# Between two attentions: image-wise normalisation, a weight fold from transposed weights, and a spread in a score slot

**Trace summary.** How to read it: one execution, slowest core, us unless ns; L and a number is a source line. 1 busy time by engine, 2 the same in 40 slices (tenths; PEclk the granted TensorE clock), 3 DMA queues, 4 the chain that set the end, 5 groups by cost and what they waited for, 6 DMA issues and landing times.

```text
span 436.8 us, 5625 instructions
## 1 busy us (share of the span) xinstructions
PE 396.6 (91%) x1919; PEld 313.2 (72%) x1919; DVE 321.9 (74%) x706; ACT 300.1 (69%) x579; POOL 68.5 (16%) x72
## 2 busy tenths in 40 slices
PE   2999788969999999999999999999998999728994
PEld 2778685947888888888886788888885767526763
DVE  2578865316898888988899698889898574657555
ACT  1447687346999999999988799999983202528750
POOL 8400003021222202220221022012200000241000
PEclk9999998988999999999999999999999999959996
DMA  7940000000000000000000000000000000000002
GB/s 271 359 132 3 0 3 0 2 0 2 2 1 0 2 0 2 1 0 2 0 0 3 0 0 2 0 2 0 1 2 0 2 0 0 2 1 1 0 2 96
DMA packets 3886, 9.71 MB, mean 22 GB/s; under 512 B 530, under 2 KB 1682, under 8 KB 3730
## 3 DMA queue, kind: packets, MB, share of 16 engines
q1 hardware_dynamic: 3426, 8.39, 5.5%
q10 hardware_dynamic: 432, 0.97, 0.6%
HBM read 8.31 MB, written 1.05 MB: 21 GB/s over the span
## 4 chain that ended last, share of the span: by engine, by line
PE 76%; DVE 16%; ACT 4%; issue 3%; DMA 1%; POOLq 0%; POOL 0%; DVEq 0%; ACTq 0%
PE ps L968 12%; PE ps L984 11%; PE ps L986 11%; PE ps L985 11%; PE ps L1038 6%; DVE nmax_all L1352 6%; PE ps L905 2%; PE ps L897 2%; PE ps L916 2%; PE ps L861 2%; PE ps L836 1%; PE ps L1029 1%; PE ps L892 1%; PE ps L782 1%; DMA xq<-laid_x_queries 1%
## 5 line engine op out<-in xcount | busy, mean ns | idle before, releaser
L1352 DVE TENSOR_REDUCE nmax_all<-ps 128x1 f32<-128x1024 f32 x128 | 156.6, 1224 | 7.2 <-PE ps L986 5.4
L642 ACT ACTIVATE exps<-ps,nmax_all 128x1024 bf16<-128x1024 f32 x128 | 143.3, 1131 | 14.1 <-DVE diag_all L1357 14.0
L984 PE MATMUL ps<-qT_hi,kT_hi 128*128 128x512 f32 x256 | 104.6, 409 | 6.1 <-DVE kT_lo L1342 4.2
L986 PE MATMUL ps<-qT_hi,kT_lo 128*128 128x512 f32 x256 | 100.3, 392 | 0.0
L985 PE MATMUL ps<-qT_lo,kT_hi 128*128 128x512 f32 x256 | 100.2, 391 | 0.0
L447 POOL TENSOR_TENSOR qT_lo<-xq,qT_hi 128x1024 fp32r<-128x1024 f32 x16 | 38.5, 2408 | 201.5 <-ACT xq L632 201.5
L984 PEld LDWEIGHTS ps<-qT_hi,kT_hi 128*128 128x128 f32 x256 | 48.3, 189 | 18.9 <-issue 4.7
L968 PE MATMUL ps<-xn,wqkv 128*128 128x342 f32 (+3 forms) x256 | 59.4, 385 | 0.0
L985 PEld LDWEIGHTS ps<-qT_lo,kT_hi 128*128 128x128 f32 x256 | 48.4, 189 | 10.8
L986 PEld LDWEIGHTS ps<-qT_hi,kT_lo 128*128 128x128 f32 x256 | 48.4, 189 | 10.4
L968 PEld LDWEIGHTS ps<-xn,wqkv 128*128 128x128 f32 x256 | 43.7, 194 | 11.2 <-issue 0.5
(11 more groups left out here) (197 smaller groups left out, 514.6 us busy)
## 6 DMA issues: line engine op xcount, KB each, us to landing
wqkv<-laid_qkv_weights SPq DMA_DIRECT2D x1, 1536.0 KB, 6.3
xq<-laid_x_queries SPq DMA_DIRECT2D x2, 512.0 KB, 6.8
xk<-laid_x_keys SPq DMA_DIRECT2D x2, 512.0 KB, 8.3
x<-in_x SPq DMA_DIRECT2D x1, 1024.0 KB, 9.3
w<-in_L_ffn_W SPq DMA_DIRECT2D x1, 1024.0 KB
out<-conv_e SPq DMA_DIRECT2D x4, 256.0 KB, 2.0
band_sb<-laid_band ACTq DMA_DIRECT2D x1, 724.0 KB, 9.4
w<-in_L_attn_W SPq DMA_DIRECT2D x1, 512.0 KB, 7.1
```

Of the source, the lines that this page charges most:

```text
L642: a.activation(exps[:, n % 2, :], slot(job_slot(("score", u, n))), ACT.Exp, bias=nmax_all[:, col:col + 1], accum_out=sum_all[:, col:col + ...
L984: mm(tgt, keys_hi, qT_hi[:, u % 2, at], start=True, stop=False)
L986: last = mm(tgt, keys_lo, qT_hi[:, u % 2, at], start=False, stop=True)
L1352: v.tensor_reduce(nmax_all[:, col:col + 1], slot(place), AX_X, ALU.max, negate=True)\
```

**Starting point.**

- median of 3 runs: 438.59 us (438.52 to 439.82)
- the profiled execution's own time: 438.58 us
- its span: 436.8 us
- granted TensorE clock, mean: 0.964 of full speed
- TensorE busy: 396.6 us, 91% of the span
- VectorE busy: 321.9 us, 74%
- ScalarE busy: 300.1 us, 69%
- GpSimd busy: 68.5 us, 16%
- chain that ended last: TensorE 76%, VectorE 16%, ScalarE 4%, issue 3%

**Task.**

```python
x = x + _L0_conv_ref(_gn(x), ...)          # ends in batch norm over both images, then relu
t = _to_tokens(x)
t = t + _L1_attn_ref(_ln_t(t), ...)        # layer norm, then:
#   qkv = x @ Wqkv + bqkv
#   q, k, v = jnp.reshape(qkv, (3, b, n, d, h))
#   score = einsum('bnqh,btqh->bnth', q, k) * d ** -0.5
#   attn = softmax(score, axis=1)
#   av = einsum('bnnh,bnqh->bnqh', attn, v)
#   out = av.reshape(b, n, d * h) @ W0 + b0
t = t + _L1_ffn_ref(_ln_t(t), ...)
```

**Change tried.**

- `Wqkv` is loaded a second time, transposed by the host (`wvT`, 1.5 MB); the 24 transposes on TensorE and their six evacuations go.
- The biases' products and the first four fold groups come directly behind the local attention, ahead of the channel means. Two of them are evacuated before the batch norm's root. The last two groups come behind image 0's first projections.
- The table for the root is loaded earlier, in the drain of the local attention. The root adds epsilon itself, and the arithmetic after it is one step shorter.
- GpSimd scales image 1, and VectorE applies ReLU and adds `x` in one instruction; ScalarE keeps image 0.
- `LN[0]` goes in two parts, one for each image. The first projections wait for image 0 alone.
- Image 1's spread becomes a job of its own in the slots, ahead of score tile 4 of unit 0; the turn of the value biases becomes another, ahead of tile 4 of unit 1. With two jobs more, the slots of the values stage and the banks of the second layer norm change places.

```diff
-        FOLD_AT = (5, 7, 6, 5, 7, 6)
+        FOLD_AT = (6, 7, 1, 2, 6, 7)
-        LN_PARTS = [((0, 1, 2, 3),), ((0, 1), (2, 3)), ((0, 1, 2), (3,))]
+        LN_PARTS = [((0, 1), (2, 3)), ((0, 1), (2, 3)), ((0, 1, 2), (3,))]
+        EXTRA_AT = {"spread": (0, 4), "biases": (1, 4), "turned": (HEADS + 1, 4)}
-        SUMS_SLOT = (1, 0)
+        SUMS_SLOT = (3, 2)
             sp.dma_start(wqkv[:, :, :, :], t["qkv_weights"]).then_inc(wqkv_in, 16)
+            sp.dma_start(wvT[:, :, :, :], t["qkv_weights_T"]).then_inc(wvT_in, 16)
...
 GpSimd
+            pool.wait_ge(bn_aff, 1)
+            pool.wait_ge(folded, 2)
+            for lo, hi, _ in THIRDS:
+                third = conv_e[:, 1, lo * RUN:hi * RUN]
+                g.tensor_scalar(third, third, st[:, 30:31], st[:, 31:32], ALU.mult, ALU.add).then_inc(bn_scaled, 1)
...
 ScalarE
-            load_table(ACT.Sqrt)
+                if s == CONV_TILES:
+                    load_table(ACT.Sqrt)
-            take_transposed(0, 2)
-            act.wait_ge(bn_eps, 1)
-            a.activation(st[:, 26:27], st[:, 26:27], ACT.Sqrt).then_inc(bn_root, 1)
-            take_transposed(2, 4)
+            take_folded(0)
+            take_folded(1)
+            act.wait_ge(bn_stats, 1)
+            a.activation(st[:, 26:27], st[:, 25:26], ACT.Sqrt, bias=norm_eps[:, :]).then_inc(bn_root, 1)
...
-            take_transposed(4, FOLD_BANKS)
+            take_folded(2)
+            take_folded(3)
-            for c in range(4):
-                square(0, c)
-            take_folded(0, 2)
-            root(0, 0, 4)
+            square(0, 0)
+            square(0, 1)
+            root(0, 0, 7)
+            square(0, 2)
+            square(0, 3)
+            root(0, 1, 0)
             load_table(ACT.Exp)
-            take_folded(2, FOLD_BANKS)
...
             evacuate_keys(0)
+            take_folded(4)
+            take_folded(5)
...
 TensorE
-            for n in range(3 * HEADS):
-                last = nc.tensor.transpose(bank(n // 4, n % 4 * D, (n % 4 + 1) * D), wqkv[:, n // 3, n % 3, :],
-                                           ident[:, :])
...
+            for n in range(4):
+                fold_products(n)
-            for c in range(4):
-                channel_means(0, c, x1, "mean", c)
-            fold_products(0)
-            fold_products(1)
-            for c in range(4):
-                variances(0, 0, 4, c)
-            fold_products(2)
-            fold_products(3)
-            for c in range(4):
-                spread(0, c, c)
-            fold_products(4)
-            fold_products(5)
+            channel_means(0, 0, x1, "mean", 3)
+            channel_means(0, 1, x1, "mean", 4)
+            pe.wait_ge(x1_ready, 6)
+            channel_means(0, 2, x1, "mean", 5)
+            channel_means(0, 3, x1, "mean", 6)
+            variances(0, 0, 7, 0)
+            variances(0, 0, 7, 1)
+            variances(0, 1, 0, 2)
+            variances(0, 1, 0, 3)
+            spread(0, 0, 3)
+            spread(0, 1, 4)
...
+            pe.wait_ge(LN[0]["out"], 1)
             project("queries", 0)
+            pe.wait_ge(LN[0]["out"], 2)
             project("keys", 0)
+            fold_products(4)
+            fold_products(5)
...
+            def spread_rest(n):
+                pe.wait_ge(LN[0]["rstd"], 2)
+                for i in range(8, 16):
+                    last = mm(bank(n + i // 4 - 2, i % 4 * P, (i % 4 + 1) * P), row_sel[:, i, :], rstd[:, 1, :],
+                              start=True, stop=True)
+                last.then_inc(job_ps, 1)
...
 VectorE
+                        inst = v.scalar_tensor_tensor(x1_at, third, 0.0, x_at, ALU.max, ALU.add)
...
+                    if (u, n) == EXTRA_AT["spread"]:
+                        dve.wait_ge(job_ps, JOB_AT["spread", 0, 0] + 1)
+                        place = 2 * job_slot(("spread", 0, 0))
+                        for c in (2, 3):
+                            at = slice(c * 512, (c + 1) * 512)
+                            v.tensor_tensor(xn[:, at], centred[:, at], bank(place + c - 2), ALU.mult)\
+                                .then_inc(LN[0]["out"], 1)
```

More of the change, by code:

```diff
@@ L194, in build @@
             band = conv_mask.enter_context(nc.sbuf_tensor("band_sb", [P, PER_IMAGE, BAND], BF16))
+            wvT = conv_mask.enter_context(nc.sbuf_tensor("wvT", [P, HEADS, 3, C], F32))
         xn_hi = sb("xn_hi", [P, N], F32R)
@@ L213, in build @@
         FOLD_BANKS = 3 * HEADS // 4
-        FOLD_AT = (5, 7, 6, 5, 7, 6)
[L217 to L223, removed]
+        FOLD_AT = (6, 7, 1, 2, 6, 7)
+        VB_BANK = 0
         fold_flat = fold[:, :, :, :].rearrange("p h j d -> p (h j d)")
@@ L241, in build @@
         mask_in = sem("mask_landed")
-        conv_w_in, cols_in, wqkv_in, w0_in, ffn_in = (sem(n) for n in (
-            "conv_w_landed", "cols_landed", "wqkv_landed", "w0_landed", "ffn_landed"))
+        conv_w_in, cols_in, wqkv_in, wvT_in, w0_in, ffn_in = (sem(n) for n in (
+            "conv_w_landed", "cols_landed", "wqkv_landed", "wvT_landed", "w0_landed", "ffn_landed"))
         out_sem = sem("out_stored")
@@ L258, in build @@
             sem(n) for n in ("cs_ps", "cg_sb", "cm_sb", "ce_sb", "cr_sb", "cn_sb", "ct_ps", "ct_sb", "co_ps", "cx_sb"))
-        bn_eps, bn_root = (sem(n) for n in ("bn_eps", "bn_root"))
-        bn_aff, bn_relu, x1_ready = sem("bn_aff"), sem("bn_relu"), sem("x1_ready")
-        f_T_ps, f_T_sb, f_m_ps, f_m_sb = (sem(n) for n in ("fold_T_ps", "fold_T_sb", "fold_m_ps", "fold_m_sb"))
+        bn_stats, bn_root = (sem(n) for n in ("bn_stats", "bn_root"))
+        bn_aff, bn_relu, bn_scaled, x1_ready = (sem(n) for n in ("bn_aff", "bn_relu", "bn_scaled", "x1_ready"))
+        f_m_ps, f_m_sb = (sem(n) for n in ("fold_m_ps", "fold_m_sb"))
         vb3_ready, norm_consts = sem("vb3_ready"), sem("norm_consts")
@@ L337, in unit_jobs @@
                     jobs += [("keys", u + 1, 0), ("queries", u + 1, 0)]
-                if (u, n) == TURN_AT:
-                    jobs.append(("turned", 0, 0))
+                for kind, at in EXTRA_AT.items():
+                    if at == (u, n):
+                        jobs.append((kind, 0, 0))
                 jobs.append(("score", u, n))
             return jobs
-        TURN_AT = (HEADS + 1, 4)
+        EXTRA_AT = {"spread": (0, 4), "biases": (1, 4), "turned": (HEADS + 1, 4)}
         JOBS = [("queries", 0, 0), ("keys", 0, 0)] + [job for u in range(UNITS) for job in unit_jobs(u)]
@@ L452, in _ @@
                 if u == 1:
-                    pool.wait_ge(f_m_ps, FOLD_BANKS)
                     pool.wait_ge(LN[0]["out"], 4)
@@ L565, in _, with take_folded @@
                     take_job(*STEP_JOB[s])
-            load_table(ACT.Sqrt)
[L568 to L578, removed]
-            take_transposed(0, 2)
-            act.wait_ge(bn_eps, 1)
-            a.activation(st[:, 26:27], st[:, 26:27], ACT.Sqrt).then_inc(bn_root, 1)
-            take_transposed(2, 4)
+                if s == CONV_TILES:
+                    load_table(ACT.Sqrt)
+            def take_folded(n):
+                act.wait_ge(f_m_ps, n + 1)
+                a.copy(fold_flat[:, n * 512:(n + 1) * 512], bank(FOLD_AT[n])).then_inc(f_m_sb, 1)
+            take_folded(0)
+            take_folded(1)
+            act.wait_ge(bn_stats, 1)
+            a.activation(st[:, 26:27], st[:, 25:26], ACT.Sqrt, bias=norm_eps[:, :]).then_inc(bn_root, 1)
             act.wait_ge(bn_aff, 1)
             act.wait_ge(folded, 2)
[L587 to L590, removed]
-            take_transposed(4, FOLD_BANKS)
+            for lo, hi, _ in THIRDS:
+                third = conv_e[:, 0, lo * RUN:hi * RUN]
+                a.activation(third, third, ACT.Relu, scale=st[:, 30:31], bias=st[:, 31:32]).then_inc(bn_relu, 1)
+            take_folded(2)
+            take_folded(3)
             def square(k, c):
@@ L629, in evacuate_queries @@
                     act.wait_ge(q_split, u)
+                else:
+                    act.wait_ge(LN[0]["out"], 2)
                 for dst, signal in ((qT_hi[:, u % 2, :], q_hi), (queries_full, q_full)):
@@ L669, in _ @@
                         weights_exponential(0)
-                    if (u, n) == TURN_AT:
+                    if (u, n) == EXTRA_AT["turned"]:
                         take_turned(0, 2 * job_slot(("turned", 0, 0)))
@@ L690, in _ @@
             square(1, 1)
-            root(1, 0, 2)
+            root(1, 0, 6)
             add_beta(0)
@@ L694, in _ @@
             square(1, 3)
-            root(1, 1, 4)
+            root(1, 1, 0)
             load_table(ACT.Exp)
@@ L868, in _ @@
                         mean_shift(1, j)
-            pe.wait_ge(wqkv_in, 16)
-            pe.wait_ge(cx_sb, N // P)
-            for n in range(3 * HEADS):
-                last = nc.tensor.transpose(bank(n // 4, n % 4 * D, (n % 4 + 1) * D), wqkv[:, n // 3, n % 3, :],
-                                           ident[:, :])
-                if n % 4 == 3:
-                    last.then_inc(f_T_ps, 1)
```

(155 more changed lines are left out.)

**Outcome.** Change in run time: -0.79%.

| | before | after |
|---|---|---|
| median | 438.59 us (436.82 to 440.13, 7 runs) | 434.97 us (434.04 to 436.27, 7 runs) |
| ratio | | 0.9921, 95% interval 0.9896 to 0.9946 |
| the profiled execution's own time, span | 438.58, 436.8 us | 434.97, 433.2 us |
| busy TensorE, VectorE, ScalarE, GpSimd | 396.6, 321.9, 300.1, 68.5 us | 391.1, 322.7, 295.7, 70.7 us |
| granted clock, mean over the profiled execution | 0.964 | 0.963 |

The kernel became 0.8% faster, 3.5 us by the ratio. The 17 runs of the kernel before in the last row were taken beside the last two experiments; 13 others, taken beside the first four, have a mean granted clock of 0.9589.

A forecast was written before the change was run, and what follows sets the result against it. The handover chain to the first score, then TensorE, was taken to bound the kernel. From 438.6 us, 2.1 for the rearrangement and 1.2 for the clock came off: 435.3 us, between 432.4 and 437.6.

The forecast's parts named there:

- the rearrangement: Stage between the two attentions and the score slots: earlier first score less work paid later, net gain 2.1 us.
- The chain: Serial handovers up to the first score: fold groups (6.1 us) and half the spread (1.9 us) leave, 8.0 us.
- a later square: Layer norm's chain: ScalarE squares image 1 only behind image 0's root, an estimated 1.3 us more on TensorE.
- The means start late: Channel means ahead of the layer norm: start 2.0 us late, after the late root and 0.8 us given back.
- The root: Batch normalisation's root: stands behind two fold-bank evacuations, starts near 68.5 us instead of 65.75, 2.8 us late.
- the 0.8 us that were to come back: Between root and means: one VectorE step less and image 0's normalisation released by itself give back 0.8 us.
- The table load ahead of the last copies: Drain of the convolution: the 1.28 us load goes ahead of ScalarE's copy feeding the last values, charged 1.2 us.
- The jobs between the scores: Behind the first score: image 1's spread, 1.9 us, and the biases' transposes, 0.2 us, paid as TensorE work.
- stutter: In the score slots: about 0.5 us lost beside the moved jobs' own work.
- The small turn of the biases: Biases' transposes as a TensorE job between scores, cost 0.2 us.
- The clock: Before the first score: idle shrinks from 4.22 to about 2 us, and a shorter slow stretch gains 1.2 us.
- The slower ending: Late root idles TensorE; means, variances and spreads at half clock (about 4 us more), first scores too: 440 us.

The follow-up runs named there:

- the last two experiments: Changed kernel with fold groups 2 and 3 put back into the chain, ratio 0.9998; changed kernel with table and root ahead of the evacuations, 430.68 us.
- the first four: Kernel before with the added load alone, 438.41 us; both kernels behind 100 matmuls, 458.26 and 453.05 us; changed kernel with slot jobs ahead of first score, 431.94 us.

**Why the prediction came out right, and which steps of it missed.**

The prediction was 435.3 us and 434.97 us were measured. The mechanism was the right one in outline: a shorter chain, a later root, jobs to be paid between the scores, less slow clock. But two costs and one gain of the sum were too small and nearly cancel, so that the number came out this close is luck in part. The forecast put 2.1 us to the rearrangement and 1.2 to the clock; as far as the traces and the mean clocks tell, the first was worth about nothing at one clock and the second some 2.5 us.

The main cause of the measured 3.5 us is the rearranged stage: four of six fold groups and half of the spread have left the layer norm's chain, which is 6.4 us shorter from the channel means to the first score, and over all runs TensorE spends less time at 1.2 GHz. Two experiments show that the gain is there. With 100 matmuls put ahead of both kernels, so that both finished the local attention at the same point (75.44 and 75.21 us), they took 458.26 and 453.05 us; between there and the first scores the kernel before drops to 1.2 GHz three times, the changed kernel once. And with two fold groups put back into the chain alone, the ratio to the kernel before was 0.9998: the gain was gone.

How the gain divides into chain and clock is an estimate. The mean granted clock over the runs rose from 0.9595 to 0.9650. Taken as (1 - clock) times span, which holds where TensorE sets the pace, that is 17.7 us lost to the clock before and 15.2 after: 2.5 of the 2.95 us by which the mean times differ. For the pair behind 100 matmuls the same estimate gives 21.9 and 15.5 us, at most 1.7 of it from a slow stretch in the local attention of the kernel before. In the first pair of traces the clock gave nothing (0.88 of full speed from 60 to 104 us in both), and there the 2.8 us won up to the first score are offset by 2.7 us behind it. At one clock the 6.4 us are paid for by later means and by jobs between the scores. That longer waits of TensorE are what lowers its clock fits the traces: after the 4.22 us wait before the first score the scores were slow in all three traces of the kernel before and its variants, after the 2.2 us wait of the changed kernels in two of four. But no run varies the wait alone.

- The chain: forecast 8.0 us of TensorE work out and 1.3 us of a later square in, 6.7 us together. The traces have 26.37 us from the means to the first score before and 19.96 after, 6.4 us less, both with the means at half speed. This step held within 0.3 us.
- The means start late: forecast 2.0 us, measured 3.6. From the read-out of the last exponential of the local attention to the means it was 69.63 - 59.65 = 10.0 us, and is 69.72 - 56.12 = 13.6. The root, forecast 2.8 us late, came 3.9 us late (6.10 us behind that read-out before, 9.99 after). It waits for two evacuated fold banks, and TensorE made them at a granted clock of 0.61 (62.44 to 65.46 us), 3.02 us for the two groups. In the execution with two fold groups put back the two groups took 2.03 us at full speed and the root came 2.8 us late, just as forecast. So what failed is the clock in this stretch, which the forecast took as full, for 1.1 us, and the 0.8 us that were to come back: from the root to the means it is 3.61 us where it was 3.88, 0.3 us less. With the table and the root put back ahead of the evacuations the kernel took 430.68 us, 4.3 us less. This was the dearest part of the change.
- The table load ahead of the last copies was priced at 1.2 us. The last evacuation came 4.81 us behind the last read-out instead of 3.25, 1.56 us later, because TensorE waited 1.55 us for the copy behind the load. The load took 1.28 us and its probe 0.20. The Trainium skill (ScalarE: Activation LUTs, section "What ACT_TABLE_LOAD costs") gives 1283 ns for the load and about 1380 ns for a drain, 2.66 us for a switch of tables. The load agrees; a drain of that size does not show here, as the last evacuation is only 1.56 us later, and the measurement decides.
- The jobs between the scores: forecast 2.1 us of work and 0.5 of stutter, 2.6 together. The score stage up to the values took 232.83 us before and 235.58 after. Taking off what half speed cost at its beginning, an estimated 2.65 us before (half of the 5.3 us at 1.2 GHz behind the first score) and 1.7 after, gives 230.2 and 233.9, so 3.7 us. The small turn of the biases, priced at 0.2 us, cost 1.1 by itself. It takes a slot, and TensorE then waits 0.53 us for ScalarE's exponential to free the next one:

```profile
118.21 0.50 PE L975 MATMUL ps<-qT_hi,kT_hi 128*128 128x512 f32 x1 [0.53 <-ACT exps L639]
```

  With both jobs moved ahead of the first score, into TensorE's 2.23 us of waiting, the kernel took 431.94 us, 3.0 us less.
- The clock: 1.2 us were counted for a shorter slow stretch at the first scores. That stretch did shrink, which is worth an estimated 0.95 us (2.65 - 1.7), but in this trace a new one, from 63 to 67 us, took about as much from the fold products. Over all runs the clock gave an estimated 2.5 us, twice the forecast.
- The slower ending, means, variances and spreads all at half clock, did not come. In this trace only the fold products, the means and the first scores were slow.

A trap was in the traces themselves. The two profiled executions differ by 3.6 us, and 3.5 of them come from where TensorE reached 2.4 GHz near the start: at about 15.3 us in one and 26.1 in the other, in work the change leaves alone. It looks like chance of the execution, which no run shows outright: with only the second load of the weights added to the kernel before, the rise stayed at 26 us and the time at 438.41, and changed kernels whose code differs only from the end of the local attention on have it at 26, 20 and 14 us. Whether early rises are more frequent in the changed kernel over all its runs is open. The time before the rise is not in the recorded clock: the three profiled executions with the late rise have the highest recorded clock among the runs of their kernels (0.964, 0.964, 0.968) and are not the fastest of them.

**What to carry to other kernels.**

Set two traces against an event ahead of the change before comparing what is behind it, and look at the mean clock of all runs, not only of the profiled one. Work taken off a chain is worth most where its place in the chain's waits keeps TensorE busy: the same two jobs that cost time between score tiles added 0.05 us in the wait before them (18.31 us from the means to the first score against 18.26). And what stands ahead of a short root on the same engine, here two evacuations of 0.59 us that had to wait for TensorE, delays everything behind it by the whole wait.

**What the runs showed of the hardware.**

TensorE can stay at 1.2 GHz through a long stretch of nearly unbroken work: in the kernel before it worked from 10.5 to 26.1 us with hardly a pause, and two matmuls of 512 columns took 1.91 to 2.05 us until then, where they take 1.02 at full speed. In the kernel after, whose instructions are the same up to there, the change came at 15.3 us. The Trainium skill (TensorE: Matmul & The Clock Gate, section "What's actually happening") says that the monitor runs free of the kernel's start, so that the number of slow matmuls varies from run to run, and that the penalty is under 1% of a typical span. The variation is there. Its size between two traces, 3.5 us or 0.8% of the span, is under that bound and as large as the gain studied here. Why the rise came so late in three of the traces, while it came at 14 to 20 us in three others, was not found.

The granted clock in the profile's rows begins only at the first change. In both traces the rows say 1.00 for 10 to 15 us, where the matmuls have the slow lengths; the length of a known matmul tells the clock there.
